# Zeroing the causal corner of the second query block on VectorE instead of masking on TensorE

## The diff under test

In the second block the diagonal items lose their mask products (four per item). Instead a VectorE minimum against a tile that holds 1e38 where a key may be seen and 0 where it may not sets the forbidden probabilities to zero in place, and `weigh` waits for that minimum. The first block keeps its masks. The tail's residual of the first block moves from 18.5 to 19.5.

```diff
+KEPT = 1.0e38
+CUT = [j for j, (b, pair, kc) in enumerate(E_ITEMS) if b and kc >= b * TB]
-TAIL_AT = ({"wo": 18.5, "residual": 18.5, "norm": 22.5, ...
+TAIL_AT = ({"wo": 18.5, "residual": 19.5, "norm": 22.5, ...
+        keep_kq = sb("keep_kq", [P, P], F32)
+        e_cut = sem("e_cut", len(CUT))
@@ scores(img, j), TensorE
-                    diagonal = kc >= b * TB
+                    diagonal = kc >= b * TB and j not in CUT
@@ weigh(j), TensorE
-                    pe.wait_ge(e_done, at(e_done, img, j + 1))
+                    if j in CUT:
+                        pe.wait_ge(e_cut, at(e_cut, img, CUT.index(j) + 1))
+                    else:
+                        pe.wait_ge(e_done, at(e_done, img, j + 1))
@@ attend(img, later), VectorE
                 for j in range(NE):
+                    if j in CUT:
+                        q0 = (E_ITEMS[j][2] - E_ITEMS[j][0] * TB) * P
+                        block = p32[j % N_P32][:, :, q0:q0 + P]
+                        dve.wait_ge(e_done, at(e_done, img, j + 1))
+                        V.tensor_tensor(block, block, keep_kq[:, None, :].broadcast_to([P, 2, P]), ALU.min)\
+                         .then_inc(e_cut, 1)
                     if run < len(ends) and j >= ends[run] + 3:
                         part = j - ends[run] - 3
                         normalize(run, part)
...
                     aside.until(j)
@@ setup, VectorE
+            step(V.tensor_scalar(keep_kq[:, :], kst[:, K_MKQ:K_MKQ + P], -KEPT, KEPT, ALU.mult, ALU.add))
```

More of the change, by code:

```diff
@@ L69 @@
 N_FILLS = 11
-TAIL_AT = ({"wo": 18.5, "residual": 18.5, "norm": 22.5, "turn": 25.5, "high": 26.5, "low": 26.5, "scores": 29.5,
+TAIL_AT = ({"wo": 18.5, "residual": 19.5, "norm": 22.5, "turn": 25.5, "high": 26.5, "low": 26.5, "scores": 29.5,
             "gate": 29.5, "best": 31.5},
```

## What the kernel has to compute

```python
q = (x @ Wq).reshape(b, s, H, D).transpose(0, 2, 1, 3)   # k and v likewise
scores = jnp.einsum('bhqd,bhkd->bhqk', q, k) / jnp.sqrt(jnp.asarray(D, x.dtype))
causal = jnp.tril(jnp.ones((s, s), dtype=bool))
scores = jnp.where(causal, scores, -jnp.inf)
attn = jax.nn.softmax(scores, axis=-1)
out = jnp.einsum('bhqk,bhkd->bhqd', attn, v)
```

## Where the time went without the edit

| quantity | value |
|---|---|
| median of 3 runs | 1657.01 us (1654.55 to 1657.74) |
| span of the profiled execution | 1654.4 us |
| TensorE (PE) busy | 1591.4 us, 96% |
| VectorE (DVE) busy | 1185.8 us, 72% |
| ScalarE (ACT) busy | 904.4 us, 55% |
| chain that ended last | PE 66%, DVE 25%, issue 4%, ACT 3% |
| granted TensorE clock | 9 tenths or more in all 40 slices |

### Profiler output for the unedited kernel

One profiled execution on the slowest core, in us unless ns is written; L12 is line 12 of the kernel. 1 busy time (PEld: TensorE's weight loads), 2 busy tenths in 40 slices (PEclk: granted clock), 3 DMA queues, 4 the chain that ended last, 5 costly groups with the idle time before them and its releaser, 6 DMA issues.

```text
span 1654.4 us, 32958 instructions
## 1 busy us (share of the span) xinstructions
PE 1591.4 (96%) x13294; PEld 1034.5 (63%) x13294; DVE 1185.8 (72%) x2537; ACT 904.4 (55%) x1329; POOL 173.6 (10%) x244
## 2 busy tenths in 40 slices
PE   5889999999999999999999999999999999999999
PEld 3534666556765666656766567665666556665676
DVE  6787777767686776957768678676777677686644
ACT  4126654566545655466554665446654566546665
POOL 2300111000300003001020010200121000300000
PEclk9999999999999999999999999999999999999999
DMA  4302001100201002010020100210011100200000
GB/s 157 90 1 65 2 22 48 49 1 1 60 10 49 1 1 68 1 49 1 1 68 2 49 1 1 68 38 12 2 40 29 49 2 1 68 1 11 1 11 11
DMA packets 25276, 47.32 MB, mean 29 GB/s; under 512 B 7410, under 2 KB 17138, under 8 KB 23844
## 3 DMA queue, kind: packets, MB, share of 16 engines
q1 hardware_dynamic: 15584, 27.75, 6.0%
q0 software_dynamic: 6048, 9.25, 2.4%
q10 hardware_dynamic: 3492, 8.21, 1.4%
HBM read 19.82 MB, written 6.29 MB: 16 GB/s over the span
## 4 chain that ended last, share of the span: by engine, by line
PE 66%; DVE 25%; issue 4%; ACT 3%; POOL 1%; DMA 1%; SPq 0%; DVEq 0%; ACTq 0%
PE ps L443 20%; PE ps L739 14%; PE ps L684 10%; DVE mx L1188 7%; PE ps L478 6%; DVE room L1375 4%; DVE acc L1359 3%; PE ps L624 3%; PE ps L531 2%; PE ps L518 1%; PE ps L450 1%; PE ps L651 1%; PE ps L482 1%; DVE u L1058 1%; PE ps L652 1%
## 5 line engine op out<-in xcount | busy, mean ns | idle before, releaser
L914 ACT ACTIVATE room<-ps,b_sb 128x512 f32<-128x512 f32 x384 | 263.1, 685 | 430.7 <-PE ps L443 430.7
L739 PE MATMUL ps<-wout_h,room 128*128 128x192 f16 x3072 | 458.7, 246 | 0.0
L1375 DVE SCALAR_TENSOR_TENSOR room<-room 128x512 f16<-128x512 f32 x384 | 262.9, 688 | 183.7 <-ACT room L922 181.4
L739 PE MATMUL ps<-wout_l,room 128*128 128x192 f16 x1536 | 377.5, 246 | 0.0
L739 PEld LDWEIGHTS ps<-wout_h,room 128*128 128x128 f16 x3072 | 285.8, 98 | 35.5 <-issue 3.2
L894 ACT ACTIVATE room<-ps 128x1024 f32<-128x1024 f32 (+3 forms) x288 | 224.8, 811 | 149.6 <-PE ps L482 112.2
L1188 DVE TENSOR_REDUCE mx<-ps 128x2 f32<-128x1024 f32 (+3 forms) x288 | 265.5, 952 | 35.4 <-PE ps L628 18.3
L922 ACT ACTIVATE room<-room 128x512 f16<-128x512 f32 x384 | 241.9, 630 | 33.9 <-PE ps L739 0.4
L684 PE MATMUL ps<-room,v 128*64 128x512 f32 (+3 forms) x1152 | 231.7, 486 | 1.0 <-DVE o L1320 1.0
L739 PEld LDWEIGHTS ps<-wout_l,room 128*128 128x128 f16 x1536 | 150.2, 98 | 27.1
L624 PE MATMUL ps<-qk 96*128 96x512 f16 (+3 forms) x576 | 151.9, 330 | 12.9 <-DVE mx L1188 9.6
(11 more groups left out here) (203 smaller groups left out, 2319.7 us busy)
## 6 DMA issues: line engine op xcount, KB each, us to landing
xc<-x_ch SPq DMA_DIRECT2D x8, 768.0 KB, 5.7
qk<-qk_all SPq DMA_DIRECT2D x96, 64.0 KB, 2.4
out<-acc ACTq DMA_DIRECT2D x16, 384.0 KB, 2.3
qk<-qk_all POOLq DMA_DIRECT2D x93, 64.0 KB, 2.5
xt<-x_tok SPq DMA_DIRECT2D x7, 768.0 KB, 7.0
qk<-qk_all POOLq DMA_DIRECT2D x96, 32.0 KB, 2.0
qk<-qk_all SPq DMA_DIRECT2D x93, 32.0 KB, 2.4
room<-w_in SPq DMA_DIRECT2D x2, 1024.0 KB, 13.6
```

What stands on the lines that cost most here:

```text
L739: mm = pe.matmul(dst, hid[:, s, tok], w[:, n, :], start=(k == 0 and m == 0 and t % 2 == 0), stop=False, skip_group_check=True)
L914: act.activation(h32[:, i % N_H, :], ps[:, H_BANK[i], :], ACT.Gelu, scale=1 / (U_SCALE * W_SCALE), bias=b1_sb[:, n:n + 1])\
L1375: V.scalar_tensor_tensor(out=h_l[:, s, :], in0=h32[:, s, :], scalar=A_SCALE, in1=h_h[:, s, :], op0=ALU.mult, op1=ALU.subtract)\
```

## Timing with the edit

The kernel now needs 1.3% more time.

The changed kernel took 1678.78 us in the median of four runs (1675.68 to 1680.13), the kernel before 1655.78 us in the runs beside it. The ratio is 1.0133, with a 95% interval of 1.0119 to 1.0147: slower by about 22 us (19.7 to 24.3; the two medians lie 23.0 apart). The median is 0.8 us above the upper end of the predicted range.

The account below looks back on a forecast made before the run. TensorE was taken to bound the second query block. Per image, 2.4 us lost in the last run of four less 0.55 gained in the others made 1.85 us, 15 us in eight: 1671.5 us, range 1664 to 1678.

Parts of the forecast that it names:

- The bound and the prices: Second query block: TensorE sets the pace, masks hold it 0.12 us per diagonal item, one VectorE minimum takes 0.42 us.
- the small gains: Items 16 to 19: a wait eats about 0.4 of 0.48 us; items 24 to 27: about 0.45 us kept.
- The last four items: Items 32 to 35: minima stand between normalizing and gate work in VectorE's order, delaying the last value products 2.4 us.
- The step that failed: Behind the last value products, at the expert product: 2.4 us pass on in full; net 15 us in eight images.
- The residual: First block's later residual keeps its place in VectorE's order, but for a weight piece in the first image; worth nothing.

## Looking back

### Why the prediction was right in direction and too low in size

**The main cause.** The kernel became slower because the minima of an image's last four diagonal items (32 to 35) stand in VectorE's program between other work, and TensorE's value products now wait for them. VectorE first waits 1.02 us for the first of these exponentials, then runs a minimum (0.42 us), the normalizing of the run before (1.39), a gate step, a second minimum, a gate chain of about 2.2 us and only then the third and fourth minimum. TensorE stands idle for 0.85 and 1.68 us. A smaller part of the loss, about 6 of 22 us, is TensorE's clock, which in five of eight images of the profiled execution fell to its lower level around the end of the second wait. With mask products put back in these four items alone, and eight minima of twelve kept, the kernel took 1653.73 us, 0.9984 of the time before; all twelve minima cost about 22 us.

**The bound and the prices: right, the small gains not in their split.** It was predicted that TensorE sets the pace of the second block and that the masks hold it for 0.12 us per diagonal item. From the scores of item 28 to the value product of item 32, with the scores of three diagonal items between, the changed kernel is 0.36 us shorter. The minimum was estimated at 0.42 us and measured 0.423. The two other groups of four diagonal items, 16 to 19 and 24 to 27, gained 0.17 and 0.31 us per image, where about 0.08 and 0.45 were predicted. The sum of 0.48 is near the predicted 0.55, but its split is not as predicted: in the second group the first minimum stands behind the first block's second normalization (in the last image it starts at 1545.80, 0.68 us after its exponential ends), which the prediction left out.

**The last four items: right.** A delay of 2.4 us was predicted from VectorE's order; in an image whose clock stays up, the stretch from the scores of item 28 to the last value product became -0.36 + 0.89 + 1.90 + 0.06 = 2.49 us longer, where 0.89 and 1.90 are the steps with the two waits. The net of such an image came to 2.01 us at the end of its attention and 1.93 us at the next one, where 1.85 was predicted. With the gate step and the gate chain moved from between the minima into the expert products, these two steps grew by 0.26 and 0.05 us alone.

**The step that failed.** The prediction passed the wait on "in full" and at its own length, 15 us in eight images, as if TensorE came out of it as fast as it went in. It did not. In five of eight images of the profiled execution the granted clock fell to the lower level in the second wait or just behind it, and the value products or the first expert products ran at about half speed (in the last image expert products start 0.43 us apart instead of 0.22), 1.09 us more per image. With idle products put into the two waits, at the same wait, the lower clock was gone and the kernel took 1672.27 us, 6.5 us less than the changed kernel and 0.8 us above the predicted 1671.5. So the missing term is 6.5 us, and 8 x 1.93 + 6.5 = 21.9 us is about the measured difference (22 us by the ratio, 23.0 between the medians). The trace itself shows 5.4 us of it, five drops in the fastest of the four runs (mean granted clock 0.994); the other three, at 0.991 and 0.992, would fit more drops, which is not shown. The sum itself ends 0.5 us low: 15 us on the 1657.01 us it started from are 1672.0, not 1671.5. The Trainium skill (TensorE: Matmul & The Clock Gate, section "What's actually happening") says that a clock gate sets the array's clock by how busy it has been recently; the trace agrees in the last image: 1.00 up to the second wait, 0.58 and 0.57 in the next two stretches of 2 us, 1.00 after.

**The residual: right, as far as the traces show.** Moved by one item it was predicted to keep its place in VectorE's order, but for the first image, and to be worth nothing. In the first image a weight piece of 2.29 us now precedes it, and there the stretch from the scores of item 20 to those of item 28 became 0.12 us longer instead of 0.31 shorter, 0.4 us in all. No run moved the residual alone.

**What stays open.** Where the gate chain could stand at no cost was not found: moved into the expert products it costs 7.6 us even without any minima, as the next image's statistics then come later from VectorE and TensorE waits 1.17 us for them (fourth image), where it did not wait before. Why the clock fell in five images and not in the other three, at the same waits, is open too.

### What to carry to other kernels

When work moves from the bounding engine to one with idle time, write down the second engine's program order around the new operation and add up what stands ahead of it; its busy share (72% here) says nothing on that. Eight minima that stood at mostly free places of the order gained 2 us (1655.99 to 1653.73), four that stood around a gate chain cost 25 (1653.73 to 1678.78), the fall of the clock included. And where the sum gives the bounding TensorE a new wait, add a term for its clock, or fill the wait with idle products, which gave back 6.5 us of about 22 here.

### What the runs showed of the hardware that was not expected

Two waits of 0.85 and 1.68 us with 0.87 us of products between them were followed by the lower clock in five of eight images; a stretch of 6 us around it has a mean granted clock of 0.72 in each of the five. In the other three, with the same waits, the clock stayed at 1.00. With idle products in the two waits, or with a single wait of 0.22 us left there, it did not fall there in any of eight images. TensorE's busy time hides this, since products at the lower clock count as busy for longer: the value products of items 34 and 35 count 1.55 us at the lower clock and 0.87 at the higher.
